# K's projection folded inside the first pass, and the loop's buffers and transposes rearranged

### What is the reference?

```python
xn = layernorm(x)                       # no gain, no bias
# branch 1 (weights 1024 x 1024)
key = xn @ Wk.T + bk; value = xn @ Wv.T + bv; query = xn @ Wq.T + bq
kp = tanh(key @ Wkp.T + bkp) * phase_scale
qp = tanh(query @ Wqp.T + bqp) * phase_scale
mr, mi = cumsum over chunks of 64 rows of value*cos(kp), value*sin(kp)
ret = (mr*cos(qp) + mi*sin(qp)) / 32
s = xn + (layernorm(ret)*ln_g + ln_b) @ Wo.T + bo
# branch 2, for each chunk of 128 rows: two of 64 experts (1024 x 1024)
proj = mean(xn over the chunk) @ hyperplanes
e1 = bits of (proj > 0); e2 = e1 with its weakest bit flipped
g = silu(0.5 * (xn @ E[e1] + xn @ E[e2]))
out = x + s * g
```

### What does the change do?

K's fold (`fold(0)`) moves from behind the gate into the first pass, between and after the row sums of chunks 10 to 17, with Wkp and Wk loaded first; the row sums use the banks `E_ps` and `O_ps`, since the fold has the others. Wo is loaded during chunks 20 to 27, Wqp at 28 and 29, Wv ahead of the gathers of x. Two of Wo's pieces lie in `xnT` buffers instead of x buffers. The transposes of the next tile are made in pairs in a tile's last two quarters, and VectorE's halves for them in pairs in the second and third quarter. There are 6 x buffers instead of 7, 3 buffers for silu's output instead of 2, and an expert's product is made 2 steps behind its quarter instead of 3.

```diff
 NHC = 2 * NC
-NX = 7
+NX = 6
 NSL = 7
 LAST = NSTEP + 5
-ELAG = 3
-NG = 2
+ELAG = 2
+NG = 3
 NY = 3
...
         wo_f = [ew[k][:, h * 2048:(h + 1) * 2048].bitcast(F32)
-                for k in (2, 3, 6) for h in range(2)] + [xb[k][:] for k in (5, 6)]
+                for k in (2, 3, 6) for h in range(2)] + [xnT[k][:].bitcast(F32) for k in (1, 2)]
         row2 = [retT[w][0:2, :].bitcast(F32) for w in range(2)]
...
+            for hh in range(2):
+                half_of_phase("wkp", 4, hh)
+            for q in range(4):
+                quarter(wk_sb, "wk", d_wk, q)
             for c in range(NC):
                 row_stats(c)
-                if 22 <= c < 24:
-                    half_of_phase("wkp", 4, c - 22)
-                if 26 <= c < 30:
-                    quarter(wk_sb, "wk", d_wk, c - 26)
-            g.wait_ge(p_emb, NC)
-            for j in range(NJ):
-                g.dma_start(out=wo_f[j], in_=wo_h[j * 128:(j + 1) * 128, :]).then_inc(d_wo, 16)
-            for hh in range(2):
-                half_of_phase("wqp", 0, hh)
+                if 20 <= c < 28:
+                    g.dma_start(out=wo_f[c - 20], in_=wo_h[(c - 20) * 128:(c - 19) * 128, :]
+                                ).then_inc(d_wo, 16)
+                elif 28 <= c < 30:
+                    half_of_phase("wqp", 0, c - 28)
             for q in range(4):
                 quarter(wq_sb, "wq", d_wq, q)
+            g.dma_start(out=W["wv"][:], in_=w_h["wv"]).then_inc(d_w["wv"], 16)
...
             g.wait_ge(v_idx, 1)
-            for p in range(5):
+            for p in range(NX):
                 gather_x(p)
-            g.dma_start(out=W["wv"][:], in_=w_h["wv"]).then_inc(d_w["wv"], 16)
-            g.wait_ge(p_fold, 16)
+            g.wait_ge(p_row, 2)
             gather_other(0)
...
             g.wait_ge(v_accb, 1)
-            gather_x(5)
-            gather_other(2)
-            gather_hub(2)
-            gather_x(6)
             g.wait_ge(p_fold, 32)
...
             gather_hub(1)
+            gather_hub(2)
+            gather_other(2)
             gather_hub(3)
...
-            for c in range(NC):
+            def row_sums(c):
                 t.wait_ge(g_rstd, c + 1)
-                for half, bank in ((0, K_ps), (1, Q_ps)):
+                for half, bank in ((0, E_ps), (1, O_ps)):
                     i = t.matmul(bank[0:32, :], zst[:, c * 32:(c + 1) * 32],
...
+            def fold(w, wp, wn, landed):
+                for m in range(16):
+                    q = 16 * w + m
+                    if q >= 3:
+                        t.wait_ge(a_fold, q - 2)
+                    d0, half = m // 2, m % 2
+                    if m % 4 == 0:
+                        t.wait_ge(landed[m // 4], 16)
+                    for j in range(NJ):
+                        i = t.matmul(fold_bank[q % 3][:, :],
+                                     wn[:, d0 * D + j * 128:d0 * D + (j + 1) * 128],
+                                     wp(j, half * 512, half * 512 + 512),
+                                     start=(j == 0), stop=(j == NJ - 1))
+                    i.then_inc(p_fold, 1)
+                    if w == 0 and m % 2 == 1:
+                        row_sums(10 + m // 2)
+                    if w == 1 and m in (5, 9):
+                        t.wait_ge(v_bcol, 1)
+                        transposes((m - 5) // 2)
+                        transposes((m - 5) // 2 + 1)
+            for c in range(10):
+                row_sums(c)
+            t.wait_ge(d_w["wkp"], 32)
+            fold(0, wkp_sb, wk_sb, d_wk)
+            for c in range(18, NC):
+                row_sums(c)
             t.wait_ge(v_nat, 1)
-            t.matmul(V_ps[0][0:32, 0:1], murs_n, ones_f[:, 0:1], start=True, stop=True)
+            t.matmul(V_ps[1][0:32, 384:385], murs_n, ones_f[:, 0:1], start=True, stop=True)
             t.wait_ge(d_id, 16)
...
-            def fold(w, wp, wn, landed):
-                for m in range(16):
-                    q = 16 * w + m
-                    if q >= 3:
-                        t.wait_ge(a_fold, q - 2)
-                    d0, half = m // 2, m % 2
-                    if m % 4 == 0:
-                        t.wait_ge(landed[m // 4], 16)
-                    if w == 0 and m in (6, 10):
-                        transposes((m - 6) // 2)
-                        transposes((m - 6) // 2 + 1)
-                    for j in range(NJ):
-                        i = t.matmul(fold_bank[q % 3][:, :],
-                                     wn[:, d0 * D + j * 128:d0 * D + (j + 1) * 128],
-                                     wp(j, half * 512, half * 512 + 512),
-                                     start=(j == 0), stop=(j == NJ - 1))
-                    i.then_inc(p_fold, 1)
...
             t.wait_ge(v_idx, 1)
-            t.wait_ge(d_w["wkp"], 32)
             bias_rows(0, wkp_sb)
             bias_cols(0)
-            t.wait_ge(v_bcol, 1)
-            fold(0, wkp_sb, wk_sb, d_wk)
+            t.wait_ge(d_w["wqp"], 32)
+            t.wait_ge(v_row, 2)
+            bias_rows(1, wqp_sb)
...
                          start=True, stop=True).then_inc(p_cm, 1)
-            t.wait_ge(d_w["wqp"], 32)
-            bias_rows(1, wqp_sb)
             fold(1, wqp_sb, wq_sb, d_wq)
...
                         i.then_inc(ready, 1)
-                        if nm == "wck" and n + 4 < 4 * NT:
-                            transposes(n + 4)
+                        if s >= 2 and tt + 1 < NT and nm != "wv":
+                            transposes(4 * tt + 2 * s + (1 if nm == "wcq" else 0))
                         if nm == "wcq":
...
                 s.wait_ge(p_T, G + 1)
+                if G == 4:
+                    s.wait_ge(v_wo, 16)
+                    s.wait_ge(v_accb, 1)
                 if tt >= 3:
...
                     in_=fold_bank[q % 3][:, :], func=AF.Copy).then_inc(a_fold, 1)
-                if q in (5, 9):
-                    evict((q - 5) // 2)
-                    evict((q - 5) // 2 + 1)
+                if q in (21, 25):
+                    evict((q - 21) // 2)
+                    evict((q - 21) // 2 + 1)
...
                         i.then_inc(a_u, 1)
-                        if w == 0 and n + 4 < 4 * NT:
-                            evict(n + 4)
+                        if st_ >= 2 and tt + 1 < NT:
+                            evict(4 * tt + 2 * st_ + w)
...
                 v.wait_ge(p_nat, 1)
-                own.inc(v.tensor_copy(out=msum, in_=V_ps[0][0:32, 0:1]))
+                own.inc(v.tensor_copy(out=msum, in_=V_ps[1][0:32, 384:385]))
                 own.inc(v.tensor_copy(out=natT, in_=V_ps[1][0:32, 0:384]))
                 own.wait()
-                for half, bank in ((0, K_ps), (1, Q_ps)):
+                for half, bank in ((0, E_ps), (1, O_ps)):
                     own.tell(v.tensor_scalar(out=emb[:, half * 512:half * 512 + 512],
...
             bias_col_out(0)
-            for G in range(5):
+            wo_acc(yb[:, 0:D], C_G, v_accg)
+            bias_row_out(1)
+            for G in range(4):
                 xn_half(G)
-            wo_acc(yb[:, 0:D], C_G, v_accg)
-            wo_acc(gb[:], C_B, v_accb)
-            bias_row_out(1)
+            wo_acc(gb[:, 0:D], C_B, v_accb)
             wo_centred()
...
                                                    op1=ALU.subtract))
-                if n + 5 < 4 * NT:
-                    xn_half(n + 5)
+                if n % 4 in (1, 2) and n // 4 + 1 < NT:
+                    xn_half(n // 4 * 4 + 2 + 2 * (n % 4))
+                    xn_half(n // 4 * 4 + 3 + 2 * (n % 4))
                 if phases:
```

### What does the profiler show before the change?

One profiled execution on the slowest core, in us unless ns is written; L12 is line 12 of the kernel. 1 busy time (PEld: TensorE's weight loads), 2 busy tenths in 40 slices (PEclk: granted clock), 3 DMA queues, 4 the chain that ended last, 5 costly groups with the idle time before them and its releaser, 6 DMA issues.

```text
span 1024.1 us, 17778 instructions; the slowest of 8 cores (982.3 to 1024.1 us)
## 1 busy us (share of the span) xinstructions
PE 877.2 (86%) x5871; PEld 539.4 (53%) x5871; DVE 789.7 (77%) x1090; ACT 520.5 (51%) x897; POOL 370.7 (36%) x348
## 2 busy tenths in 40 slices
PE   5955769967999989987999989787998998999984
PEld 1211334645666656655666656455655665666641
DVE  5734139166999979977999987678897997999984
ACT  0000122366666747654766665446565765676650
POOL 2324200201454444444444444343544443433321
PEclk9987889989999999989999998989999998999998
DMA  8999994854799999999999999999999999999951
GB/s 225 280 218 242 175 221 84 163 84 83 138 186 187 180 189 175 198 182 187 196 169 188 184 186 184 180 187 183 193 185 189 186 175 193 189 160 181 169 106 52
DMA packets 36602, 180.10 MB, mean 176 GB/s; under 512 B 7456, under 2 KB 7584, under 8 KB 22048
## 3 DMA queue, kind: packets, MB, share of 16 engines
q0 software_dynamic: 31184, 161.51, 85.5%
q1 hardware_dynamic: 5328, 17.46, 5.9%
HBM read 327.83 MB, written 16.78 MB: 337 GB/s over the span
## 4 chain that ended last, share of the span: by engine, by line
DMA 35%; DVE 22%; issue 19%; PE 15%; ACT 5%; POOL 2%; DVEq 1%; ACTq 0%; SPq 0%; POOLq 0%
DMA xb<-x,idx 19%; DMA ew<-ew,idx 11%; DMA xb<-x 5%; DVE work L965 5%; DVE work L1007 5%; DVE work L950 4%; ACT work L686 4%; PE E_ps L599 3%; DVE work L973 3%; PE K_ps L494 2%; PE Q_ps L494 2%; DVE retT L987 2%; PE V_ps L494 1%; PE K_ps L450 1%; PE O_ps L536 1%
## 5 line engine op out<-in xcount | busy, mean ns | idle before, releaser
L599 PE MATMUL E_ps<-ew,xnT 128*128 128x512 bf16 x1024 | 245.7, 392 | 42.2 <-DMA ew<-ew,idx 41.2
L680 ACT ACTIVATE work<-work 128x1024 f32<-128x1024 f32 x64 | 67.7, 1058 | 240.2 <-DVE work L1007 240.2
L599 PEld LDWEIGHTS E_ps<-ew,xnT 128*128 128x128 bf16 x1024 | 101.2, 100 | 161.1 <-issue 62.7
L965 DVE TENSOR_TENSOR_SCAN work<-mask,work 128x1024 f32<-128x1024 bf16 x64 | 146.8, 2293 | 4.6
L346 POOL DMA_INDIRECT ew<-ew,idx x64 | 90.1, 1408 | 142.7 <-PE E_ps L599 127.0
L360 POOL DMA_INDIRECT out<-yb,idx x64 | 74.0, 1156 | 178.3 <-DVE yb L1037 170.1
L578 PE MATMUL K_ps<-xnT,wck_sb 128*128 128x256 bf16 x1024 | 134.4, 289 | 1.3 <-ACT work L653 1.3
L536 PE MATMUL O_ps<-wo_sb,retT 128*128 128x512 bf16 x512 | 121.5, 380 | 8.6 <-DVE yb L1025 8.4
L578 PE MATMUL Q_ps<-xnT,wcq_sb 128*128 128x256 bf16 x1024 | 128.6, 281 | 0.0
L578 PE MATMUL V_ps<-xnT,wv_sb 128*128 128x256 bf16 x1024 | 123.8, 275 | 0.0
L661 ACT ACTIVATE work<-work,psc 128x256 f32<-128x256 f32 x256 | 116.2, 500 | 12.7 <-ACT work L653 1.1
(11 more groups left out here) (163 smaller groups left out, 1054.8 us busy)
## 6 DMA issues: line engine op xcount, KB each, us to landing
xb<-x SPq DMA_DIRECT2D x32, 512.0 KB, 6.6
ew<-wo POOLq DMA_DIRECT2D x6, 512.0 KB, 6.0
ew<-wkp POOLq DMA_DIRECT2D x2, 1024.0 KB, 15.5
wcq_sb<-wk POOLq DMA_DIRECT2D x4, 512.0 KB, 7.5
ew<-wqp POOLq DMA_DIRECT2D x2, 1024.0 KB
work<-wq POOLq DMA_DIRECT2D x4, 512.0 KB, 30.3
wv_sb<-wv POOLq DMA_DIRECT2D x1, 2048.0 KB, 42.7
ew<-ew,idx POOLq DMA_INDIRECT x128
```

The costliest lines, as they stand in the source:

```text
L599: i = t.matmul(E_ps[:, :], xnT_of(hc // 4, j, h), ew[q][:, j * 512:(j + 1) * 512], start=(q < 4 and j == 0), stop=(q >= 4 and j == NJ - 1))
L965: at_a = own.inc(v.tensor_tensor_scan(out=w1, data0=mask[:], data1=w1, initial=0.0, op0=ALU.mult, op1=ALU.add))
```

### How fast was the old version?

| | |
|---|---|
| median of 3 runs | 1031.15 us |
| the profiled execution | 1025.99 us |
| its slowest core's span (core 6) | 1024.1 us |
| spans of the 8 cores | 982.3 to 1024.1 us, granted clock 0.940 to 0.953 |
| PE / DVE / ACT / POOL busy | 86% / 77% / 51% / 36% |
| DMA | 180.10 MB moved, mean 176 GB/s; HBM read 327.83 MB |
| two expert gathers in the chain, issued at 577 and 632 us | 38.7 and 42.2 us from issue to landing |
| K's fold, Q's fold, first group to last, in the chain | from 136.8 us; to 190.7 us |
| chain that ended last | DMA 35%, DVE 22%, issue 19%, PE 15%, ACT 5% |

### What happened to the run time?

The edit cost 4.1% of the run time.

The kernel after takes 1072.57 us (median of 4 runs, 1071.44 to 1091.68) against 1031.52 us before: a ratio of 1.0414, 95% interval [1.0346, 1.0482]. It is slower by 41 us, where 22 us less was forecast. Ratios leave disturbed runs out; where too few of a kernel's runs were left, its medians are given without an interval.

The account below looks back on a forecast made before the run. The prediction saw a serial path ahead of the loop and gapless DMA in it as the bounds. From 1031 us it took 20 for the earlier loop start and 5 for experts, added 3 for x waits: 1009 us, range 993 to 1027.

Parts of the forecast that it names:

- The first pass ends some 12 us later: Ahead of the loop: same bytes, DMA nearly full until 134 us, so the first pass was let end some 12 us later.
- VectorE then has ... some 25 us, and the loop begins near 174: After the first x lands near 145 us: two halves, one Wo sum, centring; loop begins near 174 instead of 194 us.
- I book 3 us lost: In the loop: an odd chunk's x is gathered two quarters before use instead of three; 3 us lost.
- strongest danger: In the loop: x waits add up on VectorE's chain, 42.7 us doubled, giving 1052 us; slower by over 1% had 0.11.
- DMA is the true limit: In the loop: if DMA is the limit, waits for x replace waits for experts; offered beside the 3 us booked lost.
- Transposes in pairs ... I give them nothing: In the loop: pairs move work of equal size between quarters; no gain or loss booked, nor for the third silu buffer.
- The 5 us from experts a step earlier: At 150 to 180 and 210 to 225 us: earlier experts fill some half-idle DMA, gaining another 5 us at most.

### Why was the prediction wrong?

**The main cause.** The kernel became 41 us slower for two reasons, the loop's the larger (some 25 us). In the loop, six buffers of x and the transposes in pairs left an odd chunk's gather only two steps (some 24 us) ahead of its use, where every chunk had three before. The loop's changes alone took 1.0248 [1.0203, 1.0293] of the kernel before. The pairs of transposes alone, with leads of five and four steps, took 0.9982, with six buffers added 1.0308, and with seven buffers and only the gather issued two steps later 1.0292 [1.0218, 1.0367]: the late gather is the cause. Ahead of the loop, the first pass grew by more than what was taken from behind it, so that the loop began at 216.7 instead of 194.4 us on the slowest core; this start with seven buffers of x and the old loop took 1032.79 against 1017.3 us.

**"The first pass ends some 12 us later": it was 48.** The gate ended at 153.9 instead of 105.9 us, where the prediction's step means 118. That is 36 of the 43 us by which the loop began later than forecast (216.7 against 174). With K's fold put back behind the gate and all other loads of the pass left where the change put them, the gate ended at 126 us, so 28 us are the fold's place: its whole length, nothing of it was hidden. The other 20 us are, by an estimate, some 17 for Wo's 4.2 MB, which now had to move before the pass could end, and some 3 for the sixth buffer in place of the seventh. The prediction took DMA as the pass's only limit and let the fold run beside it. But TensorE works in order: the row sums that free x's buffers stood between and behind the fold's groups, one in 5.4 us, and SyncE, which issues x's loads, waited for them for 43.0 us from 59 to 103 us (DMA share 0.36 from 60 to 90 us, 0.90 with the fold moved away). Before that TensorE had little to do, since Wkp and Wk went first and one chunk of x took 34.7 us. Two stretches that each used mostly one resource came one after the other.

**"VectorE then has ... some 25 us, and the loop begins near 174": the work was rightly sized, and its path was another.** It took 22.6 us, from 190.3 to 212.9 us. The prediction let it start when the first x lands; x was hardly waited for (2.7 us). From the gate to the loop it meant 56 us, and 62.8 were measured, against 88.5 before. What led to VectorE's work was Wo's first sum on VectorE (163.0 to 173.7 us), for which Q's fold waits, then six groups of that fold: the fourth half of xn waits for a transpose behind them, and VectorE's order puts Wo's second sum and centring behind that half. Before, the first transposes lay in K's fold and the Wo work ran from 146 to 180 us, beside both folds. This rests on the chain and on VectorE's wait of 10.7 us for the transposes; no kernel with another order was run. With the fold put back the same tail followed, the loop began at 210.4 us on core 1, and the time was 1.0427 [1.0362, 1.0492] of the kernel before, not to be told from the change's 1.0414.

**"I book 3 us lost" for the later gathers of x: this term was some 25 to 30 us.** The prediction itself set a lead of 24 us against 40 us in the queue (which expert gathers had taken), and still booked 3; the gathers of x took 20 to 27 us from issue to landing in the kernel after, and from 300 to 900 us 7 of some 12 odd chunks were late, by up to 12.7 us. The prediction gave as its strongest danger that these waits add up on VectorE's chain, with 1052 us. That VectorE's chain pays is what happened in the loop, but not by that sum: it doubled the wait of 42.7 us, while in the same window the wait became 50.9 us, and the loop's loss was 25 to 30 us. Taking waits of at most 5.4 us, 42.7 in all, away altogether had gained nothing (0.9982; waits of 33.9 us for stores came in their place); with single waits of up to 12.7 us the loss was there.

The reasoning against the danger was that DMA is the true limit, so that a wait for x only replaces one for experts. The limit did not stay where it was: DMA's share from 300 to 900 us fell from 1.01 with the pairs alone to 0.97 with the late gather (188 to 181 GB/s), and TensorE's waits for expert weights disappeared. DMA was full during a stall and short of work 10 to 20 us behind it (with the late gather, share 0.44 and 0.24 in two stretches of 5 us after a stall of 12.6 us). The likely course, from the code and this order of time, is that a late x holds VectorE in mid-step, with ScalarE and then TensorE behind it, so that expert slots come free late. The granted clock fell too, from 0.98 with the pairs alone to 0.94 with the late gather, and stood at 0.50, its lower level, right behind such stalls; how much of the loss is this clock was not separated. Between these two runs the count of matmul records in that window fell from 4029 to 3893, 3.4%, and of VectorE's operations from 683 to 652, 4.5%; the time rose by 3.1%.

The Trainium skill, DMA: Bandwidth & Descriptors, section "Two DMAs through the same engine are not ordered", says that descriptors of one queue on one DMA engine start in order. The trace fits this without testing it: a gather of x issued at 679.66 us, right behind two of expert weights and a store, was awaited until 706.4 us.

**"Transposes in pairs ... I give them nothing": right.** Alone they took 0.9982 [0.9946, 1.0017], although TensorE waited 26.4 us in 600 for the copies; its waits for expert weights fell from 41.2 to 27.7 us. **The 5 us from experts a step earlier**, which were to fill idle DMA ahead of the loop, were not seen: DMA's share was still 0.55 from 180 to 210 us, and the first gather of an expert that neighbouring chunks share was issued at 213.7 us, 3 us before the loop, as it waits for Wo's centring. In the loop the experts' new place was not resolved: the pairs with six buffers, without it, took 1.0308, and the loop with it 1.0248, with intervals that overlap.

The Trainium skill, Perfetto Trace Analysis, section "Optimization Strategy", says that a gap that keeps repeating on the engine that should be saturated can mean that there is not enough room for the next tile, as in the number of buffers. Here gaps of about 10 us on VectorE came with six buffers, but also with seven once the gather was issued late, so a buffer count alone would not have told: what counted was how early the buffer's transfer began.

### What carries over to other kernels?

Count, for every gathered operand, the steps from its issue to its first use, and compare the shortest lead with the time from issue to landing: with the transposes in pairs, leads of five and four steps of some 12 us cost nothing, and leads of three and two cost 3%, for gathers that took 20 to 27 us. Look at the longest single wait as well as at the sum. A stage that DMA bounds hides compute only if that compute does not stand in front of what frees the load buffers; between two releases it may take no longer than a load does. Here a release came every 5.4 us, and 0.5 MB at the 225 GB/s seen with a full DMA would take 2.3. That a finer interleaving would have hidden the fold was not tested. When transposes or other handshakes move to a later stage, look at what stands behind them in the order of the engine at the other end.

### What had not been expected of the hardware

A DMA share of 1.0 in the loop was no proof that waits for DMA could be exchanged freely: from 1.01 it fell to 0.97 when one small transfer (512 KB for each chunk of x, against four expert gathers of 1 MB) was issued two steps later. And 26.4 us of new TensorE waits in 600 us cost nothing that was measurable, while DMA was still at 1.01.
